# Reordering the start and the hub hand-over of an eight-core graph layer

## The chip, the cores and the metric

The kernel runs on all 8 cores of one Trainium2 chip, four samples on each core. A core has five engines, each with its own instruction queue that is worked off in order: TensorE (PE in the rows; its weight loads are PEld), VectorE (DVE), ScalarE (ACT), GpSimd (POOL) and SyncE (SP, which here only issues DMAs and waits). The engines wait for each other by semaphores. The metric is the device time in microseconds of the slowest core. Before the change three runs gave 73.14, 73.19 and 73.23 us, a median of 73.19.

## The reference

For each sample x (256 x 1024, normalised along the 1024 nodes) the layer is

```python
h = jnp.maximum(_layernorm(x, axis=-1), 0.0)
adj_top = _construct_adj(h, 8)      # hub graph: the 8 nodes after the best one by mean feature, and the diagonal
xr = jnp.swapaxes(h, 1, 2)
g = jax.nn.relu(_gc(xr, adj_top, W1, b1))
y = _gc(g, adj_top, W2, b2)         # _gc: (adj / degree) @ (x @ W.T + b)
return x + jnp.swapaxes(y, 1, 2)
```

W1 and W2 are both the 256 x 256 input called adj. The graph that `_construct_adj` builds joins every node to the same 8 "hub" nodes and to itself, so the multiplication by it needs no matrix: a node's row is its own product plus the sum over the hubs, and only the 8 hub columns are different.

## The kernel before

A core holds four samples n = 0..3, each cut into two tiles (n, k) of 128 features by 1024 nodes. The order of work is written out by hand, per engine; nothing is scheduled by a tool.

Start. SP issues the load of tile (0,0), then adj, then the other seven tiles (lines 333 to 338). TensorE makes the biases a column (`bias`), runs matmuls on an identity matrix whose results nobody reads (`warm`), transposes adj (`weights_raw`), warms again, and starts the first product (`gemm1`) of sample 0 with the unscaled weights. VectorE computes mean and variance of a tile (`bn_part` twice, `bn_end`), ScalarE the square root (`std_dev`), VectorE a Newton step (`norm`, or its five steps one by one in the loop at line 944), and ScalarE writes the normalised tile h with the ReLU (`h_tile`). Row maxima of adj become a power-of-two scale (`row_max` to `row_scale`); scaled weights are transposed (`weights`) and copied back (`weights_back`). A bound on the layer's values goes POOL, PE, VectorE, PE, VectorE (`bound`, `bound_row`, `bound_largest`, `bound_all`, `bound_copy`).

Middle. A column sum over h (`colsum`) ranks the nodes (`rank`), and register loads of the ranks let ScalarE and POOL fetch the hub columns of a first product (`gather`) once that product has been copied out of PSUM (`set_aside`). From the hub columns VectorE makes a bias (`bias1`), ScalarE the layer's g (`g_tile`), VectorE adds the hubs' share (`add_q`), and the hub columns of g are overwritten (`hub_value`, `set_hubs_f32`: half of them by ScalarE, half by POOL). Only then may the second product (`gemm2`) of sample 0 start.

End. `gemm2` for the four samples in turn, `output` on VectorE, stores from SP, a flag that decides on an (untaken) general path. `add_bias2(n, m)` adds the second bias to x ahead of `output(n, m)`; POOL does it for samples 0 and 1.

The three PSUM units `ps_ring[0..2]` are used in turn by the products; `PE_ORDER` (line 257) lists TensorE's steps with the unit as last number.

Of the kernel before, what the change touches and what calls it, by code (L numbers as in the profile page):

```python
# [7 lines left out]
def adjacency_gnn_kernel(nc, x, adj, b1, b2, out):  # L8
# [23 lines left out]
    KT = S // P  # L32
# [20 lines left out]
    with ctx:  # L53
# [192 lines left out]
        def when_flagged(eng, body, flag=None):  # L246
# [3 lines left out]
            with eng.If_ne(flag, 0):  # L250
                for n in range(B):
# [4 lines left out]

        PE_ORDER = (("bias",), ("warm", 6), ("weights_raw",), ("warm", 13),
# [73 lines left out]
        def _(sp):  # L331
# [21 lines left out]

            sp.wait_ge(s_stored, 16 * stores)

            def any_sp(n):
                for k in range(KT):
                    sp.dma_start(any_x[:, k], x[n, k * P:(k + 1) * P, :]).then_inc(a_x, 16)

                sp.wait_ge(a_dve, ITEMS * n + ITEMS)  # L360
                for k in range(KT):
                    sp.dma_start(out[n, k * P:(k + 1) * P, :], any_out[:, k]).then_inc(a_stored, 16)
                sp.wait_ge(a_stored, 16 * KT * (n + 1))

            when_flagged(sp, any_sp, flag)

        @block.gpsimd
        def _(pool):
# [103 lines left out]
            bound()  # L472
            w_split()
            add_bias2(0, 0)
            add_bias2(0, 1)
            scales()
            for n in range(1, B):
                for k in range(KT):
                    if n in PRODUCT1_F32:
                        continue  # L480
                    if n not in HI_ON_ACT:
                        h_high(n, k)
                    h_low(n, k)
# [3 lines left out]
            hubs += [hub_registers(pool, n) for n in (2, 3)]  # L487
            add_bias2(1, 0)
            add_bias2(1, 1)
            gather(pool, pool.tensor_copy, hubs[2], 2)  # L490
# [9 lines left out]
        def _(act):  # L500
# [7 lines left out]
            def weights_scaled():  # L508

                act.wait_ge(s_wscale, 1)  # L510
                for m in range(KT):
                    nc.scalar.activation(w_scaled[:, m], adj_sb[:, m], ACT.Copy, scale=setup[:, WSC, m:m + 1]
                                         ).then_inc(s_wscaled, 1)

            def weights_raw_back():

                act.wait_ge(w_raw_transposed, 1)
                nc.scalar.activation(w_raw[:, :, :].rearrange("p k s -> p (k s)"), ps_ring[2][:, 1], ACT.Copy
                                     ).then_inc(w_raw_ready, 1)

# [84 lines left out]
            std_dev(0, 0)  # L605
            weights_raw_back()
            h_tile(0, 0)
            std_dev(0, 1)
            weights_scaled()
            std_dev(1, 0)  # L610
            h_tile(0, 1)
            std_dev(1, 1)
            weights_back()
            h_tile(1, 0)
# [9 lines left out]
            h_tile(3, 1)  # L624
            h_high(3, 0)
            h_high(3, 1)
            colsum_back()
            set_aside(1, 0)
# [6 lines left out]
            g_tile(0, 1)  # L635
            g_tile(1, 0)
            g_tile(1, 1)
            set_hubs_f32(0, hubs0)
            g_high(1, 1)
# [33 lines left out]
        def _(dve):  # L673
# [44 lines left out]
            def bias_copy():  # L718

                dve.wait_ge(s_bias_rows, 1)  # L720
                V.tensor_copy(bias_t[:, :], ps_bias).then_inc(s_bias_t, 1)
                V.tensor_reduce(st(BABS).rearrange("p (m o) -> p m o", o=1),
                                ps_bias[:, 0:KT].rearrange("p (m o) -> p m o", o=1), AX.X, ALU.max,
                                apply_absolute_value=True).then_inc(s_b1abs, 1)

            def row_max():
# [77 lines left out]
            def norm(n, k):  # L804
                for step in (inverse_std, newton_a, newton_b, newton_c, shift):
                    step(n, k)
# [124 lines left out]
            identity()  # L931
            bias_copy()
            for hf in range(NH):
                bn_part(0, 0, hf)
            bn_end(0, 0)
            norm(0, 0)
            row_max()
            bn_part(0, 1, 0)
# [4 lines left out]
            row_inverse()  # L943
            for tile, then in zip(TILES[1:], TILES[2:]):
                bn_part(*then, 0)
                if then == TILES[2]:
                    row_scale()
                inverse_std(*tile)
# [17 lines left out]
            bias1(0)  # L966
            bias1(1)
            excess(0)
            hub_excess_of_mean(0)
            add_q(0, 0)  # L970
            set_aside(2, 1)
            add_q(0, 1)
            hub_value(0)
            set_aside(3, 0)
            bias1(2)
# [123 lines left out]
        def _(pe):  # L1099
            MM = nc.tensor.matmul  # L1100
            pe.wait_ge(consts, 3)
            pe.wait_ge(s_ident, NQ + 1)

# [117 lines left out]
            def flag():  # L1221
# [4 lines left out]
                MM(ps_flag, rows_used[0:last, :], flags[0:last, :], start=True, stop=True).then_inc(s_flagall, 1)  # L1226

            def warm(count):

                for _ in range(count):  # L1230
                    MM(ps_ring[2][:, 0, 0:P], ident[:, :], ident[:, :], start=True, stop=True)  # L1231

            for step in PE_ORDER:
                {"colsum": colsum, "gemm1_k0": gemm1_k0, "gemm1_k1": gemm1_k1, "gemm2": gemm2, "sums": sums,
                 "warm": warm, "weights": weights, "weights_raw": weights_raw, "bias": bias,
                 "bound_row": bound_row_of_all, "bound_all": bound_to_all, "flag": flag}[step[0]](*step[1:3])
# [67 lines left out]
```

## Time and profile before

| what | us |
|---|---|
| median of three runs | 73.19 |
| the profiled execution | 72.93 |
| its span on the slowest core (core 5) | 71.1 |
| spans of cores 0 to 7 | 70.9, 71.1, 71.0, 70.7, 71.1, 71.1, 69.5, 70.5 |
| PE, DVE, ACT, POOL busy on core 5 | 61.1, 54.2, 47.6, 33.5 |
| share of PE in the chain that ended last | 82% |

The profile is of one execution; the span runs from the first to the last instruction of a core, and the time of a run is 1.8 us longer than the longest span (72.93 against 71.1). A timeline row is: start, duration, engine, line, operation, tile written and tiles read, how many; in brackets how long the engine had been idle and what ended it. PE counts two records for one fp32 matmul. An instruction's start minus that of the one before it is what the earlier one costs the engine in a busy stretch, a little less than its duration, since neighbours overlap.

### The profile page before, as it was taken

The numbers are of one execution on the slowest core, as the hardware profiler recorded it, in microseconds if no ns is written. First come the engines' busy times: TensorE is split into PE (matmuls) and PEld (weight loads), VectorE is DVE, ScalarE is ACT, GpSimd is POOL, SyncE is SP. The second block draws the span as 40 slices with busy tenths as digits, with TensorE's granted clock in tenths as the row PEclk, the third lists the DMA queues.
The fourth block names the chain that finished last, engine by engine and source line by source line (L and its number), as shares of the span: only waits on it lengthen the run. The fifth ranks groups of instructions, "written<-read, shape, count | busy, mean of one in ns | idle before, by whom it ended". The sixth has DMA issues, their size and how long they took to land.

```text
span 71.1 us, 1183 instructions; the slowest of 8 cores (69.5 to 71.1 us)
## 1 busy us (share of the span) xinstructions
PE 61.1 (86%) x298; PEld 32.2 (45%) x298; DVE 54.2 (76%) x163; ACT 47.6 (67%) x92; POOL 33.5 (47%) x98
## 2 busy tenths in 40 slices
PE   0079999999999999999999977999999999999000
PEld 0079998454354333464444423444443444447000
DVE  4756999916999988459297999999999999476300
ACT  1701477719497869999889999999999995000000
POOL 5000004006967999999705981989738450000000
PEclk9999999999999999999999999999999999999965
DMA  0898999993000000000000000000606806786440
GB/s 10 297 252 237 270 302 313 378 309 136 9 0 9 0 0 0 0 0 0 0 9 0 0 0 9 0 0 0 286 9 249 341 5 279 311 342 248 173 145 0
DMA packets 3025, 8.76 MB, mean 123 GB/s; under 512 B 324, under 2 KB 840, under 8 KB 3016
## 3 DMA queue, kind: packets, MB, share of 16 engines
q1 hardware_dynamic: 2864, 8.52, 35.2%
q10 hardware_dynamic: 152, 0.13, 0.5%
q8 instruction: 4, 0.07, 0.5%
q14 instruction: 5, 0.04, 0.3%
HBM read 4.46 MB, written 4.19 MB: 122 GB/s over the span
## 4 chain that ended last, share of the span: by engine, by line
PE 82%; DMA 4%; DVE 2%; POOL 2%; issue 1%; ACTq 1%; POOLq 0%
PE ps_ring L1193 32%; PE ps_ring L1166 31%; PE ps_ring L1231 10%; PE ps_cs L1131 5%; DMA bias_rows<-b 4%; DVE g_f L862 2%; PE ps_ring L1110 1%; POOL hub_p L325 1%; PE ps_mv L1217 1%; ACTq L501 1%; POOL g_f L451 1%; DVE h_f L927 1%; PE ps_ring L1121 1%; PE ps_mv L1205 0%; PE ps_mv L1210 0%
## 5 line engine op out<-in xcount | busy, mean ns | idle before, releaser
L1193 PE MATMUL ps_ring<-g_split,w_t 128*128 128x512 f16 (+1 forms) x78 | 15.9, 363 | 0.0
L927 DVE SCALAR_TENSOR_TENSOR h_f<-ps_ring,sc,x_sb 128x512 f32<-128x512 f32 (+1 forms) x17 | 11.6, 714 | 2.1 <-PE ps_ring L1193 2.0
L1193 PEld LDWEIGHTS ps_ring<-g_split,w_t 128*128 128x128 f16 x78 | 7.6, 98 | 8.3 <-issue 0.6
L768 DVE BATCH_NORM_STATS2 stats<-x_sb 128x6 f32<-128x512 f32 x16 | 10.8, 682 | 0.0
L1166 PE MATMUL ps_ring<-h_split,w_t 128*128 128x512 f16 x48 | 10.5, 379 | 0.0
L543 ACT ACTIVATE h_f<-x_sb,nmr,rstd 128x1024 f32<-128x1024 f32 x8 | 9.9, 1237 | 0.3
L429 POOL TENSOR_TENSOR h_split<-h_f,h_split 128x1024 f16<-128x1024 f32 x4 | 8.5, 2134 | 0.2
L1193 PE MATMUL ps_ring<-g_f,w_t 128*128 128x512 f32 x16 | 7.1, 597 | 0.8 <-POOL g_f L451 0.8
L916 DVE SCALAR_TENSOR_TENSOR g_split<-g_f,q,g_split 128x1024 f16<-128x1024 f32 x6 | 7.5, 1280 | 0.2
L1166 PE MATMUL ps_ring<-h_f,w_t 128*128 128x512 f32 x16 | 7.7, 612 | 0.0
L576 ACT ACTIVATE g_f<-g_f,bq,sc 128x1024 f32<-128x1024 f32 x6 | 7.4, 1230 | 0.0
L1166 PE MATMUL ps_ring<-h_f,w_raw 128*128 128x512 f32 x16 | 7.2, 592 | 0.0
L1231 PE MATMUL ps_ring<-ident 128*128 128x128 f32 x38 | 7.2, 369 | 0.0
L1166 PEld LDWEIGHTS ps_ring<-h_split,w_t 128*128 128x128 f16 x48 | 4.7, 100 | 5.4 <-ACT g_f L561 0.2
L1231 PEld LDWEIGHTS ps_ring<-ident 128*128 128x128 f32 x38 | 6.9, 281 | 0.0
L325 POOL COPY hub_p<-g_f 128x2 f32 x24 | 5.4, 281 | 2.3 <-ACT g_f L561 1.6
L537 ACT ACTIVATE std<-meanvar,eps_t 128x1 f32<-128x1 f32 x8 | 2.3, 293 | 6.0 <-DVE meanvar L773 5.9
L469 POOL TENSOR_SCALAR x_sb<-x_sb,bias_t 128x1024 f32<-128x1024 f32 x4 | 4.9, 1222 | 2.6 <-issue 2.6
L602 ACT ACTIVATE g_split<-g_f,q 128x1024 f16<-128x1024 f32 x5 | 5.5, 1136 | 0.0
L561 ACT ACTIVATE g_f<-ps_ring 128x1024 f32<-128x1024 f32 x5 | 5.0, 1014 | 0.3 <-PE ps_ring L1166 0.3
L1193 PEld LDWEIGHTS ps_ring<-g_f,w_t 128*128 128x128 f32 x16 | 3.0, 190 | 4.6 <-issue 4.6
L402 POOL TENSOR_SCALAR setup<-setup 128x1 f32<-128x1 f32 x2 | 0.5, 264 | 9.2 <-DVE setup L746 9.2
(114 smaller groups left out, 85.7 us busy)
## 6 DMA issues: line engine op xcount, KB each, us to landing
x_sb<-x SPq DMA_DIRECT2D x8, 512.0 KB, 9.7
out<-h_f SPq DMA_DIRECT2D x6, 512.0 KB, 2.8
out<-h_f SPq DMA_DIRECT2D x3, 256.0 KB, 2.7
adj_sb<-adj SPq DMA_DIRECT2D x1, 256.0 KB, 4.3
out<-h_f SPq DMA_DIRECT2D x1, 128.0 KB, 2.7
out<-h_f ACTq DMA_DIRECT2D x1, 128.0 KB, 3.1
bias_rows<-b ACTq DMA_DIRECT2D x2, 1.0 KB
```

The costliest lines, as they stand in the source:

```text
L325: ins = copy(hub_p[:, n, :, t:t + 1], g_f32[:, n, :, bass.ds(v, 1)])
L429: pool.tensor_tensor(h_split[:, n, 1, k], h_f32[:, n, k], h_split[:, n, 0, k], ALU.subtract).then_inc(s_hlo[n][k], 1)
L543: nc.scalar.activation(h_f32[:, n, k], x_sb[:, n, k], ACT.Relu, bias=nmr[:, n, k:k + 1], scale=rstd[:, n, k:k + 1], accum_out=h_sum[:, k, ...
L561: nc.scalar.activation(g_f32[:, n, m], unit("gemm1", n, m)[:, :, :].rearrange("p a n -> p (a n)"), ACT.Copy).then_inc(s_aside[n][m], 1)
L576: nc.scalar.activation(g_f32[:, n, m], g_f32[:, n, m], ACT.Relu, bias=bq[:, n, m:m + 1], scale=product1_scale(n, m), accum_out=g_sum[:, n, ...
L602: nc.scalar.activation(g_split[:, n, 0, m], g_f32[:, n, m], ACT.Identity, bias=q8[:, n, m:m + 1]).then_inc(s_ghi[n][m], 1)
L768: c.mark(V.bn_stats(stats[:, n, k, hf], x_sb[:, n, k, hf * HALF:(hf + 1) * HALF]))
L916: V.scalar_tensor_tensor(g_split[:, n, 1, m], g_f32[:, n, m], q8[:, n, m:m + 1], g_split[:, n, 0, m], ALU.add, ALU.subtract).then_inc(s_gl ...
L927: V.scalar_tensor_tensor(result[:, n, m, cols], place(n, m, cols), sc2[:, m:m + 1], x_sb[:, n, m, cols], ALU.mult, ALU.add).then_inc(s_o[n ...
L1166: ins = MM(unit("gemm1", n, m)[:, hf], w[:, m * P:(m + 1) * P], src[:, hf * HALF:(hf + 1) * HALF], start=k == 0 and z == 0, stop=k == KT - ...
L1193: ins = MM(place(n, m, cols), w[:, m * P:(m + 1) * P], src[:, cols], start=z == 0, stop=z == len(terms) - 1)
L1231: MM(ps_ring[2][:, 0, 0:P], ident[:, :], ident[:, :], start=True, stop=True)
```

## The change

Six edits, all of order and of the engine that does a step:

1. TensorE: eight matmuls on the small constant `onehot` (64 x 64) run first, without waiting for the identity; then 10 warm-ups, the transposes of adj, the bias, and 5 warm-ups (before: bias, 6, transposes, 13).
2. The copy of the transposed raw weights out of PSUM goes from ScalarE to VectorE, behind `norm(0, 0)`. `bias_copy` goes from the head of VectorE's work to just ahead of `bn_part(1, 0, 0)`. `norm(0, 1)` runs in one piece ahead of the second half of the statistics of tile (1,0), not interleaved with it.
3. ScalarE: `h_tile(0, 1)` stands ahead of `std_dev(1, 0)`, and `weights_back` between `std_dev(1, 0)` and `std_dev(1, 1)`; `colsum_back` stands between the two `h_high`.
4. POOL: `add_bias2` of sample 0 stands ahead of `w_split`, that of sample 1 behind `scales` (before: behind the register loads of the hubs).
5. VectorE: `bias1(1)` stands behind `add_q(0, 0)`, and `set_aside(2, 1)` behind `hub_value(0)`. ScalarE: `set_hubs_f32(0)` stands ahead of `g_tile(1, 1)`.
6. SP: the last wait for the stores stands behind the branch on the flag.

```diff
-        PE_ORDER = (("bias",), ("warm", 6), ("weights_raw",), ("warm", 13),
+        PE_ORDER = (("warm_early", 8), ("warm", 10), ("weights_raw",), ("bias",), ("warm", 5),
...
+            def warm_early(count):
+
+                for _ in range(count):
+                    MM(ps_ring[2][0:64, 0, 0:64], onehot[:, :], onehot[:, :], start=True, stop=True)
...
             def warm(count):
 
+                pe.wait_ge(s_ident, NQ + 1)
...
+            def weights_raw_back():
+
+                dve.wait_ge(w_raw_transposed, 1)
+                V.tensor_copy(w_raw[:, :, :].rearrange("p k s -> p (k s)"), ps_ring[2][:, 1]).then_inc(w_raw_ready, 1)
...
             bound()
-            w_split()
             add_bias2(0, 0)
             add_bias2(0, 1)
+            w_split()
             scales()
+            for k in range(KT):
+                add_bias2(1, k)
...
             std_dev(0, 0)
-            weights_raw_back()
             h_tile(0, 0)
             std_dev(0, 1)
             weights_scaled()
+            h_tile(0, 1)
             std_dev(1, 0)
-            h_tile(0, 1)
+            weights_back()
             std_dev(1, 1)
-            weights_back()
...
             h_high(3, 0)
+            colsum_back()
             h_high(3, 1)
-            colsum_back()
...
             g_tile(1, 0)
+            set_hubs_f32(0, hubs0)
             g_tile(1, 1)
-            set_hubs_f32(0, hubs0)
...
-            sp.wait_ge(s_stored, 16 * stores)
-
             def any_sp(n):
+
+                sp.wait_ge(s_stored, 16 * stores)
...
             when_flagged(sp, any_sp, flag)
+
+            sp.wait_ge(s_stored, 16 * stores)
```

VectorE at the start, the difference from the last steps of `norm(0, 0)` to the statistics of tile (0,1); `w_raw` are the raw weights, `setup` the scales, `nrm`, `rstd` and `nmr` the steps of `norm`:

```order
 L796 TENSOR_SCALAR rstd<-nrm 128x1 [waits dve_norm_chain]
 L801 TENSOR_SCALAR nmr<-meanvar,rstd 128x1 [waits dve_norm_chain]
+L724 COPY w_raw<-ps_ring 128x512 [waits w_raw_transposed]
 L729 TENSOR_REDUCE setup<-adj_sb 128x2 [waits in_adj]
 L768 BN_STATS stats<-x_sb 128x6 [waits x_in0_1]
```

The new copy waits for TensorE's transposes, and the row maxima and the statistics of tile (0,1) are queued behind it.

A little later on VectorE, from the reciprocal of the row powers to the statistics of tile (1,1):

```order
 L742 RECIPROCAL setup<-setup 128x2 [waits dve_setup_chain]
+L716 COPY bias_t<-ps_mv 128x4 [waits biases_transposed]
+L717 TENSOR_REDUCE setup<-ps_mv 128x2
 L768 BN_STATS stats<-x_sb 128x6 [waits x_in1_0]
 L746 TENSOR_SCALAR setup<-setup 128x2 [waits dve_setup_chain]
 L781 RECIPROCAL nrm<-std 128x1 [waits std_ready]
 L786 TENSOR_SCALAR nrm<-meanvar,nrm 128x1 [waits dve_norm_chain,var_ready]
-L768 BN_STATS stats<-x_sb 128x6
-L791 TENSOR_SCALAR nrm<-nrm 128x1 [waits dve_norm_chain]
-L773 BN_AGGR meanvar<-stats 128x2 [waits dve_chain]
```

The bias copies stand here now, and the steps of `norm(0, 1)` are no longer filled with statistics of tile (1,0), which follow them.

VectorE at the hubs, from the first `add_q` to the second `set_aside`; L862 is `set_aside(2, 1)` and then `set_aside(3, 0)`, L886 is `hub_value(0)`:

```order
 L902 TENSOR_SCALAR g_f<-g_f,q 128x1024 [waits g_ready0_0,q8_ready]
-L862 COPY g_f<-ps_ring 128x1024 [waits gemm1_done]
+L849 TENSOR_REDUCE hub_sum<-hub_p 128x2 [waits hub_products_gathered1,scales_ready]
+L853 TENSOR_SCALAR bq<-hub_sum,sc,b1p 128x1 [waits hub_sum_ready]
+L853 TENSOR_SCALAR bq<-hub_sum,sc,b1p 128x1
 L902 TENSOR_SCALAR g_f<-g_f,q 128x1024 [waits g_ready0_1,q8_ready]
 L886 TENSOR_SCALAR u<-g_sum,d_sum 128x1 [waits g_ready0_0,dve_hub_value_chain]
 L886 TENSOR_SCALAR u<-g_sum,d_sum 128x1 [waits g_ready0_1]
-L862 COPY g_f<-ps_ring 128x1024 [waits gemm1_done]
+L862 COPY g_f<-ps_ring 128x1024 [waits gemm1_done] x2
```

`set_aside(2, 1)` has moved behind `bias1(1)`, the second `add_q` and `hub_value(0)`.

## Rows read from the trace of the kernel before

**Rows 1.** Timeline of PE, core 5: start us, duration us, then the instruction.
```profile
4.22 2.93 PE L1231 MATMUL ps_ring<-ident 128*128 128x128 f32 x12
...
7.79 4.24 PE L1231 MATMUL ps_ring<-ident 128*128 128x128 f32 x26
11.87 3.60 PE L1166 MATMUL ps_ring<-h_f,w_raw 128*128 128x512 f32 x8
...
43.08 7.10 PE L1193 MATMUL ps_ring<-g_f,w_t 128*128 128x512 f32 x16 [0.83 <-POOL g_f L451]
```

**Rows 2.** Timeline of DVE, core 5, the start.
```profile
4.33 0.16 DVE L721 COPY bias_t<-ps_mv 128x4 f32<-128x4 f32 x1 [0.81 <-PE ps_mv L1210]
...
4.59 1.29 DVE L768 BATCH_NORM_STATS2 stats<-x_sb 128x6 f32<-128x512 f32 x2
...
6.54 0.16 DVE L781 RECIPROCAL nrm<-std 128x1 f32<-128x1 f32 x1 [0.43 <-ACT std L537]
...
7.69 0.68 DVE L729 TENSOR_REDUCE setup<-adj_sb 128x2 f32<-128x512 f32 x1
...
9.92 0.67 DVE L768 BATCH_NORM_STATS2 stats<-x_sb 128x6 f32<-128x512 f32 x1
...
16.05 0.28 DVE L750 TENSOR_REDUCE bound_row<-ps_mv 1x1 f32<-1x128 f32 x1 [1.60 <-PE ps_mv L1200]
16.26 0.67 DVE L768 BATCH_NORM_STATS2 stats<-x_sb 128x6 f32<-128x512 f32 x1
```

**Rows 3.** Timeline of ACT, core 5: the last `h_tile` and its sum.
```profile
27.11 1.23 ACT L543 ACTIVATE h_f<-x_sb,nmr,rstd 128x1024 f32<-128x1024 f32 x1
28.24 0.19 ACT L543 ACTIVATION_READ_ACCUMULATOR h_f<-x_sb,nmr,rstd 128x1 f32 x1
```

**Rows 4.** Timeline of DVE, core 5, the hub work.
```profile
36.20 0.16 DVE L849 TENSOR_REDUCE hub_sum<-hub_p 128x2 f32<-128x16 f32 x1
...
36.77 0.48 DVE L869 TENSOR_SCALAR gt<-hub_p,sc_raw,bq 128x8 f32<-128x8 f32 x2
...
38.16 1.60 DVE L902 TENSOR_SCALAR g_f<-g_f,q 128x1024 f32<-128x1024 f32 x1 [0.17 <-ACT g_f L576]
39.69 1.21 DVE L862 COPY g_f<-ps_ring 128x1024 f32<-128x1024 f32 x1
40.81 0.74 DVE L902 TENSOR_SCALAR g_f<-g_f,q 128x1024 f32<-128x1024 f32 x1
41.48 0.32 DVE L886 TENSOR_SCALAR u<-g_sum,d_sum 128x1 f32<-128x1 f32 x2
```

**Rows 5.** Timeline of POOL, core 5: the last three `h_low`, `add_bias2` of sample 1.
```profile
27.73 6.32 POOL L429 TENSOR_TENSOR h_split<-h_f,h_split 128x1024 f16<-128x1024 f32 x3
...
38.10 2.65 POOL L469 TENSOR_SCALAR x_sb<-x_sb,bias_t 128x1024 f32<-128x1024 f32 x2 [2.62 <-issue]
```

**Rows 6.** Loads of x, core 5, all eight (issue of the first at 0.75).
```profile
DMA to landing us min/median/max: 3.5/9.7/13.3
```

**Rows 7.** Timeline of DVE, core 0, the start.
```profile
6.75 1.29 DVE L768 BATCH_NORM_STATS2 stats<-x_sb 128x6 f32<-128x512 f32 x2 [1.27 <-DMA x_sb<-x]
...
14.84 0.15 DVE L781 RECIPROCAL nrm<-std 128x1 f32<-128x1 f32 x1
...
16.63 0.67 DVE L768 BATCH_NORM_STATS2 stats<-x_sb 128x6 f32<-128x512 f32 x1
```

**Rows 8.** Timeline of DVE, core 3: the first statistics.
```profile
5.43 1.29 DVE L768 BATCH_NORM_STATS2 stats<-x_sb 128x6 f32<-128x512 f32 x2
```

**Rows 9.** Timeline of PE, core 6: the second warm-up.
```profile
7.86 3.12 PE L1231 MATMUL ps_ring<-ident 128*128 128x128 f32 x26
```

**Rows 10.** Busy time by stretch, core 5: stretch, length, then PE, PEld, DVE, ACT, POOL.
```profile
43.10:66.00 22.90, 22.87 (x96) 10.55 (x96) 20.39 (x34) 16.63 (x30) 10.19 (x42) 1.00 0.41 161
```

**Rows 11.** Instructions of the program's end (L53), core 5; durations in ns.
```profile
L53 SPq DRAIN  x1: 7/7/7, 69.8 to 69.8; - x1
L53 DVEq DRAIN  x1: 22/22/22, 70.9 to 70.9; - x1
```

More of the change, by code:

```diff
@@ L487, in _ @@
             hubs += [hub_registers(pool, n) for n in (2, 3)]
-            add_bias2(1, 0)
-            add_bias2(1, 1)
             gather(pool, pool.tensor_copy, hubs[2], 2)
@@ L513, in weights_scaled @@
                                          ).then_inc(s_wscaled, 1)
[L515 to L519, printed above, removed]
             def weights_back():
@@ L931, in _ @@
             identity()
-            bias_copy()
             for hf in range(NH):
@@ L936, in _ @@
             norm(0, 0)
+            weights_raw_back()
             row_max()
@@ L943, in _ @@
             row_inverse()
-            for tile, then in zip(TILES[1:], TILES[2:]):
+            bias_copy()
+            bn_part(1, 0, 0)
+            row_scale()
+            norm(0, 1)
+            bn_part(1, 0, 1)
+            bn_end(1, 0)
+            for tile, then in zip(TILES[2:], TILES[3:]):
                 bn_part(*then, 0)
-                if then == TILES[2]:
-                    row_scale()
                 inverse_std(*tile)
@@ L966, in _ @@
             bias1(0)
-            bias1(1)
             excess(0)
@@ L970, in _ @@
             add_q(0, 0)
-            set_aside(2, 1)
+            bias1(1)
             add_q(0, 1)
             hub_value(0)
+            set_aside(2, 1)
             set_aside(3, 0)
@@ L1101, in _ @@
             pe.wait_ge(consts, 3)
-            pe.wait_ge(s_ident, NQ + 1)
             def weights_raw():
@@ L1234, in _ @@
                 {"colsum": colsum, "gemm1_k0": gemm1_k0, "gemm1_k1": gemm1_k1, "gemm2": gemm2, "sums": sums,
-                 "warm": warm, "weights": weights, "weights_raw": weights_raw, "bias": bias,
+                 "warm": warm, "warm_early": warm_early, "weights": weights, "weights_raw": weights_raw, "bias": bias,
                  "bound_row": bound_row_of_all, "bound_all": bound_to_all, "flag": flag}[step[0]](*step[1:3])
```

## The prediction, as it was put on record

> **What bounds the kernel now.** I read the chain of waits first: it names TensorE for 82% of the span, and a reader would conclude that whatever starts TensorE earlier gains. I then read TensorE's timeline [rows 1]. Nineteen warm-up matmuls and four transposes stand before the first product, which starts at 11.87; from there TensorE runs with hardly a gap until `gemm2` at 43.08, ahead of which it idles 0.83. From 43.10 to 66.00 it is busy for 22.87 of 22.90 us [rows 10], so what comes behind 43.08 moves with it: 28.0 us to the end of the span at 71.1.
>
> The third view, VectorE's timeline, corrects the first. I call the start of the statistics of tile (2,0) **the gate**: 16.26 on core 5, held up by 1.60 us of waiting for TensorE [rows 2]. On core 0 the gate is at 16.63 with no such wait [rows 7]. From the gate VectorE works without help from TensorE's pace: the last h is complete at 28.43 [rows 3], 12.2 behind it, and `gemm2` starts 26.8 behind it. So TensorE's lateness at the start costs 1.6 us on core 5 and nothing on core 0, where VectorE is the limit already. The change frees TensorE and loads VectorE; the question is where the gate goes.
>
> **TensorE's start.** The warm-ups behind the transposes fall from 13 to 5. At 0.12 us a record (26 in 3.12 [rows 9]) that takes 16 records or 1.9 us out, and the bias wait no longer stands first. The first product then starts when h(0,0) is there: about 8.9 on core 5 (norm done at 7.4, below, and 1.32 for `h_tile`, 27.11 to 28.43 [rows 3]), against 11.87. That is 2 to 3 us earlier. It is kept only as far as TensorE's later waits allow, and two of them hang on the gate: `bound_all` waits for VectorE's bound, which is computed behind the gate, and the last column sum waits for the last h.
>
> **VectorE's start.** Core 5, step by step. The first load lands at about 4.25 (0.75 and 3.5, the shortest landing, which I take to be the first load's [rows 6]); VectorE no longer waits for the bias, so statistics start at 4.3, not 4.59. Statistics, root and `norm(0, 0)` take 3.1 (4.59 to 7.69 [rows 2]): 7.4. New is the copy of the raw weights: half of the 1.21 for 1024 columns out of PSUM [rows 4], 0.6: 8.0. Row maxima, statistics of (0,1) and the row powers: 2.2 (7.69 to 9.92): 10.2. The bias copies, moved here: 0.26 (4.33 to 4.59): 10.5. First half of the statistics of (1,0) with the scale: 0.67: 11.15. `norm(0, 1)` in one piece, no longer filled: 1.15 (6.54 to 7.69): 12.3. Now ScalarE comes in between, since `h_tile(0, 1)` stands ahead of the root of (1,0): 1.32, so 13.7, and the root with its hand-overs 0.43 (the idle time ahead of 6.54): 14.1. VectorE has less than that to do meanwhile. From the reciprocal of (1,0) to the gate: 1.8 (14.84 to 16.63 on core 0 [rows 7]). **Gate at 15.9, or 11.6 behind the first load.** Before, the same way without the wait took 10.1 (4.59 to 16.26 less 1.60), and 9.9 on core 0 (6.75 to 16.63). So VectorE's way is some 1.5 to 1.7 longer, and no wait is left that could absorb it.
>
> By core: the early load of core 5 gives 15.9 (before 16.26: a gain of 0.4). On core 3 statistics begin at 5.43 [rows 8]: 17.0. On core 0 the load lands at 6.75 [rows 7]: 18.4, 1.7 later than its 16.63. The time is that of the slowest core, so late loads, hidden before, now count.
>
> **The raw copy's own wait.** VectorE now waits for the transposes, which stand behind 8 + 10 matmuls. The small ones fill the time until the identity at about 3.5 (an estimate: VectorE builds it just ahead of the bias copy, with 0.81 idle between [rows 2]). The 10 are 20 records, at 0.24 us each (2.93 for 12 [rows 1]) 4.9, at 0.12 2.4; the transposes add 0.5 to 1.0: done between 6.4 and 9.4. VectorE arrives at 7.4 on core 5: it waits 0 to 2.0, and I take 0.5; on core 3 it arrives at 8.5 and waits 0 to 0.9, on core 0 not at all. Row maxima and everything to the gate are queued behind it.
>
> On core 5 26 records in 4.24 are 9 slow and 17 fast ones: the pace doubled near 10.0, 6 us behind the first matmul; on core 6, which began like core 5, it had doubled by 7.86 [rows 1, 9]. The Trainium skill ("TensorE: Matmul & The Clock Gate", Part 1) says that the clock is released by time spent in activity, not by a count of matmuls; by that rule beginning 2.5 us earlier moves core 5's doubling to about 7.5, the transposes would be done near 8.5, and the wait is 1.1 instead of 0.5. The trace agrees only in part: two cores that began alike doubled more than 2 us apart.
>
> **The hubs.** `gemm2` waits for POOL's `set_hubs_f32(0)`, which in POOL's queue stands behind the gather of sample 2, and this waits for `set_aside(2, 1)`. That copy ends at 40.90 and `gemm2` starts at 43.08, 2.2 later. The change puts `set_aside(2, 1)` behind `bias1(1)`, the second `add_q` and `hub_value(0)`. From the first `add_q` to the copy it took 1.53 (38.16 to 39.69); now 0.67 + 0.57 + 0.67 + 0.25 = 2.15: `add_q` 0.67 (40.81 to 41.48), `bias1` 0.57 (36.20 to 36.77), `hub_value` 0.32 less an overlap [rows 4]. In this the first `add_q` has lost 0.86, because POOL's bias additions no longer run beside it (1.60 beside them, 0.74 without [rows 4, 5]). **+0.6.** Moving ScalarE's `set_hubs_f32(0)` ahead gains nothing, POOL's half being later.
>
> **The rest.** `colsum_back` between the two `h_high`: ScalarE's work up to the hub gather is the same in sum; I bound it by -0.3 and +0.3 (a wait for the ranking's first result, or an earlier ranking) and take 0. The bias additions of sample 1 ahead of the splits of h push these 2.65 back [rows 5]; the last ends at 34.05, and TensorE needs it in the last of its 48 split matmuls, some 2 us before 42.25, so 5 us of cover hide it; without them up to 2.65. The bias additions of sample 0 run while POOL waits: 0. SP's wait behind the branch: SP is done at 69.8, VectorE at 70.9 [rows 11]; SP could give back 0.2 at most, and not on the path: 0.
>
> **Sum.** Gate to `gemm2` becomes 26.8 + 0.6 = 27.4, the rest stays 28.0. Core 5: -0.4 + 0.5 + 0.6 = +0.7. Core 3's load: 17.0 + 27.4 + 28.0 = 72.4. Core 0: 70.9 + 1.7 + 0.6 = 73.2. The slowest ends at 72.4 if no load is as late as core 0's, at 73.2 if one is: 1.3 to 2.1 more than 71.1. I take 1.5, nearer to the first, because one landing of eight is thin evidence. On the profiled execution's 72.93 that is **74.4 us**; the median shown is 0.26 above that execution, which I leave inside the range.
>
> **Rivals.**
> *Faster: TensorE's start decides.* The mechanism is the early product: if VectorE's way to the gate is shorter than I sum (statistics or loads earlier, the copy overlapped), the whole 1.60 wait of core 5 goes. It decides once the gate falls below 15.65 on every core (16.26 less the 0.6 of the hubs); with the gate at 14.4 the gain is 1.9 - 0.6 = 1.3: 71.6. For it speaks the chain of waits, nearly all TensorE; against it core 0's gate, which waited for nothing. 17%.
> *No change.* All loads land as on core 5, the transposes are early: 0.6 - 0.4 = +0.2, 73.1 to 73.2. Against it: first statistics at 5.43 and 6.75 on other cores. 9%.
> *Slower, by the transposes.* TensorE stays slow up to them on a core with an early load: gate 15.9 + 2.0 = 17.9, 71.1 + 1.6 + 0.6 = 73.3, so 75.1. For it: core 5 was slow for 6 us. 14%.
> *My forecast*, slower by VectorE's way and the hubs: 60%, by itself 73.5 to 75.2.
>
> About 0.2% (0.15 us) is what a measurement can tell from no change. Faster 0.17, same 0.09, slower 0.74. The range 73.0 to 75.4 leaves out most of the first rival and the upper tail (a load later than core 0's, with 0.3 at the column sums).
>
> **What would show it.** In the changed profile: the first product near 9 to 10; VectorE's gate at 16 to 18 and no wait for `bound_row` ahead of it; a wait of TensorE at `bound_all` and at the last column sum; `set_aside(2, 1)` starting 2.1 behind the first `add_q`, which takes 0.74; TensorE idle for more than 0.83 before `gemm2`. I am wrong if the gate comes before 15.6 on the slowest core, if `gemm2` starts within 26.8 of the gate, or if loads no longer order the cores.

## The result, and the profile after

The changed kernel takes 73.75 us (median of 16 runs, 73.28 to 74.33); the kernel before took 73.21 beside it (16 runs). The ratio is 1.0069, 95% interval 1.0041 to 1.0097: slower by 0.5 us, where 1.65% was forecast. A ratio is taken from fast runs alone, those in which no half of the cores lags at a lower clock, while a median counts every run, so the two part where many runs were slow (experiments 4 and 6). The profiled execution took 73.92 us; its spans on cores 0 to 7 are 71.7, 71.8, 70.0, 71.3, 70.2, 71.7, 72.1 and 71.1.

The chain of waits on the slowest core, core 6, from the page (shares of the span):

```profile
PE 49%; DVE 20%; ACT 9%; DMA 8%; issue 5%; POOL 2%; POOLq 0%; DVEq 0%; ACTq 0%
```

TensorE had 82% of it before. Now the chain runs from the first load through VectorE, which comes ahead of TensorE at the start. VectorE on that core, its timeline from the first load to the gate:

```profile
6.53 1.29 DVE L768 BATCH_NORM_STATS2 stats<-x_sb 128x6 f32<-128x512 f32 x2 [3.01 <-DMA x_sb<-x]
...
9.63 0.68 DVE L724 COPY w_raw<-ps_ring 128x512 f32<-128x512 f32 x1
10.23 0.68 DVE L729 TENSOR_REDUCE setup<-adj_sb 128x2 f32<-128x512 f32 x1
...
12.36 0.14 DVE L716 COPY bias_t<-ps_mv 128x4 f32<-128x4 f32 x1
...
12.48 0.68 DVE L768 BATCH_NORM_STATS2 stats<-x_sb 128x6 f32<-128x512 f32 x1
...
14.28 0.68 DVE L768 BATCH_NORM_STATS2 stats<-x_sb 128x6 f32<-128x512 f32 x1
...
15.96 0.16 DVE L781 RECIPROCAL nrm<-std 128x1 f32<-128x1 f32 x1 [0.19 <-ACT std L533]
...
17.57 0.27 DVE L750 TENSOR_REDUCE bound_row<-ps_mv 1x1 f32<-1x128 f32 x1
17.77 0.67 DVE L768 BATCH_NORM_STATS2 stats<-x_sb 128x6 f32<-128x512 f32 x1
```

The wait for TensorE ahead of `bound_row` (1.60 in [rows 2]) is gone; the load is awaited instead, and from there VectorE works almost without a pause. The gate (the start of the statistics of tile (2,0)) is at 17.77, 11.24 behind the load (17.77 less 6.53). Cores 3 and 5 have 11.22 and 11.23; cores 0 and 2 have 11.34 and 11.45. Cores 1 and 7, with loads at 4.51 and 4.10, wait 0.92 and 1.22 for the transposes, and core 4 waits 0.35 for the second load.

TensorE on core 6 (timeline): the first product, `bound_all`, and `gemm2`.

```profile
11.23 3.67 PE L1169 MATMUL ps_ring<-h_f,w_raw 128*128 128x512 f32 x8 [1.24 <-ACT h_f L539]
...
20.33 0.38 PE L1208 MATMUL ps_mv<-bound_row,ones 1*128 1x2 f32 x2 [0.77 <-DVE bound_row L759]
...
44.88 7.11 PE L1196 MATMUL ps_ring<-g_f,w_t 128*128 128x512 f32 x16 [1.27 <-POOL g_f L453]
```

`gemm2` is 27.11 behind the gate, on all eight cores within 0.02; before it was 26.71 to 26.82. TensorE idles 1.27 ahead of it (0.83 in [rows 1]). Of the two waits that were forecast for TensorE on the way, the one at `bound_all` came (0.77); at the last column sum the timeline shows none. The way there, core 6, VectorE's hub work:

```profile
36.56 0.17 DVE L849 TENSOR_REDUCE hub_sum<-hub_p 128x2 f32<-128x16 f32 x1 [1.75 <-ACT hub_p L627]
...
39.52 0.76 DVE L902 TENSOR_SCALAR g_f<-g_f,q 128x1024 f32<-128x1024 f32 x1 [0.96 <-ACT g_f L572]
40.18 0.16 DVE L849 TENSOR_REDUCE hub_sum<-hub_p 128x2 f32<-128x16 f32 x1
...
41.66 2.34 DVE L862 COPY g_f<-ps_ring 128x1024 f32<-128x1024 f32 x2
```

`set_aside(2, 1)` starts 2.14 behind the first `add_q`, as forecast (2.15); the `add_q` takes 0.76 where [rows 4] has 1.60. What the forecast did not have is VectorE's idle 0.96 for ScalarE ahead of it. Nor did it have a gain behind the copy: POOL's gather of sample 2, first in the kernel before (core 5), then in the changed kernel (core 6).

```profile
41.13 1.32 POOL L325 COPY hub_p<-g_f 128x2 f32 x8 [0.38 <-DVE g_f L862]
```

```profile
43.11 1.05 POOL L325 COPY hub_p<-g_f 128x2 f32 x8 [4.75 <-DVE g_f L862]
```

In the kernel before the second `add_q` (40.81, [rows 4]) runs beside it, here none does. From the start of the copy to `gemm2` it is 3.22 (44.88 less 41.66) instead of 3.39 (43.08 less 39.69).

The end: spans and clock of two cores, and below them the last outputs of cores 0 and 6 on VectorE.

```profile
core 0: 71.7 us, clock 0.981
...
core 6: 72.1 us, clock 1.000
```

```profile
65.40 1.73 DVE L927 SCALAR_TENSOR_TENSOR h_f<-ps_ring,sc,x_sb 128x512 f32<-128x512 f32 x3 [0.62 <-PE ps_ring L1196]
```

```profile
66.57 1.72 DVE L927 SCALAR_TENSOR_TENSOR h_f<-ps_ring,sc,x_sb 128x512 f32<-128x512 f32 x3 [0.61 <-PE ps_ring L1196]
```

From `gemm2` to the last output it is 23.41 or 23.42 us on every core of both kernels. From there to the end of the span it is 4.57 on core 0 (71.7 less 67.13), 3.81 on core 6: this end, the last store and what follows it, varies by core. So the 28.0 of the forecast is 23.4 and an end of 4.6; on the core that set the time it was 27.2. Core 1 comes second (71.8) with an early load, by its wait of 0.92 and an end of 4.5, so the loads order the cores only in part.

### The profile page after: what moved, and what is told of

Its sections match the earlier page's. It is cut to its first block, busy times and chain, and to the rows that moved or that the text cites. A ratio compares the mean times of both kernels' runs of the same rounds, so it can differ in the third digit from the quotient of the medians.

```text
span 72.1 us, 1199 instructions; the slowest of 8 cores (70.0 to 72.1 us)
## 1 busy us (share of the span) xinstructions
PE 62.3 (86%) x306; PEld 32.1 (45%) x306; DVE 54.5 (76%) x164; ACT 47.0 (65%) x91; POOL 32.7 (45%) x98
## 4 chain that ended last, share of the span: by engine, by line
PE 49%; DVE 20%; ACT 9%; DMA 8%; issue 5%; POOL 2%; POOLq 0%; DVEq 0%; ACTq 0%
PE ps_ring L1196 32%; PE ps_ring L1169 12%; DMA x_sb<-x 8%; DVE stats L768 7%; PE ps_cs L1134 6%; ACT fv L527 2%; ACT h_f L539 2%; ACT g_f L572 2%; DVE g_f L862 2%; ACT g_f L557 1%; ACT h_split L545 1%; POOL hub_p L325 1%; DVE nrm L786 1%; DVE nmr L801 1%; DVE rstd L796 1%
## 5 line engine op out<-in xcount | busy, mean ns | idle before, releaser
L927 DVE SCALAR_TENSOR_TENSOR h_f<-ps_ring,sc,x_sb 128x512 f32<-128x512 f32 (+1 forms) x17 | 11.6, 713 | 2.1 <-PE ps_ring L1196 2.0
L325 POOL COPY hub_p<-g_f 128x2 f32 x24 | 4.9, 262 | 6.2 <-DVE g_f L862 4.7
L1240 PE MATMUL ps_ring<-ident 128*128 128x128 f32 x30 | 5.9, 377 | 0.1
L1240 PEld LDWEIGHTS ps_ring<-ident 128*128 128x128 f32 x30 | 5.5, 284 | 0.3 <-DVE rows_used L709 0.3
L1169 PEld LDWEIGHTS ps_ring<-h_f,w_raw 128*128 128x128 f32 x16 | 2.9, 190 | 5.0 <-issue 3.6
```

The lines of the kernel that those rows point to most:

```text
L325: ins = copy(hub_p[:, n, :, t:t + 1], g_f32[:, n, :, bass.ds(v, 1)])
L927: V.scalar_tensor_tensor(result[:, n, m, cols], place(n, m, cols), sc2[:, m:m + 1], x_sb[:, n, m, cols], ALU.mult, ALU.add).then_inc(s_o[n ...
L1169: ins = MM(unit("gemm1", n, m)[:, hf], w[:, m * P:(m + 1) * P], src[:, hf * HALF:(hf + 1) * HALF], start=k == 0 and z == 0, stop=k == KT - ...
```

## Experiments

All are timed against the kernel before; by the interval shown for it, the changed kernel stands at 1.0069. Where the intervals of two kernels do not overlap, they differ beyond the noise; in experiments 6 and 7 the first interval still touches that of the changed kernel (1.0041 to 1.0097), and the gain rests on the traces. "Gate to `gemm2`" is given as read on all cores.

**1. VectorE's start, longer by one copy.** A second raw copy into a place not read, ahead of the true one:

```diff
+                V.tensor_copy(g_f32[:, 3, 0, 0:HALF], ps_ring[2][:, 1])
                 V.tensor_copy(w_raw[:, :, :].rearrange("p k s -> p (k s)"), ps_ring[2][:, 1]).then_inc(w_raw_ready, 1)
```

> The changed kernel with the raw copy on VectorE done twice (the second result is never read), so that one more instruction of 0.65 us stands on VectorE's way ahead of the gate. My theory: gate = first load + 11.8, the time grows by 0.6 to 74.3, ratio to the kernel before 1.014 to 1.017. Rival 'VectorE's start is off the path': gate later, time unmoved, 73.75, ratio 1.007.

Measured: 74.29 us, ratio 1.0171 (1.0111 to 1.0230). Five cores have the gate 11.82 to 11.84 behind the load, 0.6 more; `gemm2` stays at 27.1 behind it. The other three first wait 0.49 to 1.16 for the transposes, and one of them, core 2 with its load at 4.24, is the slowest of this run (72.6). The median is 0.54 above that of the changed kernel, so VectorE's way at the start is on the path.

**2. The raw copy taken off VectorE** and back to ScalarE; its definition moves along (not shown).

```diff
             norm(0, 0)
-            weights_raw_back()
             row_max()
...
             std_dev(0, 0)
+            weights_raw_back()
             h_tile(0, 0)
```

> The changed kernel with the copy of the transposed raw weights back on ScalarE, between the root and h of tile (0,0), all else as changed. My theory: VectorE's way to the gate loses the copy, gate = first load + 10.5 to 10.6 (11.2 less 0.6 to 0.7), on every core, and VectorE's wait for the transposes goes; gemm2 27.1 behind the gate as before; 73.0 to 73.2 us, ratio 0.997 to 1.000. Rival 'TensorE's early start decides': h(0,0) now waits on ScalarE for the transposes, the first product is later by up to 1 us, and the time stays or grows: 73.7 to 74.3, ratio 1.007 to 1.015.

Measured: 73.74 us, 1.0087 (1.0051 to 1.0123): no gain. That is the rival's number, but not its mechanism. VectorE on core 0 in this run:

```profile
8.24 0.68 DVE L732 TENSOR_REDUCE setup<-adj_sb 128x2 f32<-128x512 f32 x1
9.27 0.69 DVE L771 BATCH_NORM_STATS2 stats<-x_sb 128x6 f32<-128x512 f32 x1 [0.35 <-DMA x_sb<-x]
...
16.21 0.67 DVE L771 BATCH_NORM_STATS2 stats<-x_sb 128x6 f32<-128x512 f32 x1
```

```profile
16.87 0.21 DVE L789 TENSOR_SCALAR nrm<-meanvar,nrm 128x1 f32<-128x1 f32 x1 [0.52 <-DVE nrm L784]
```

Two things take the 0.6 back. VectorE now arrives early at tile (0,1) and waits for its load: the gate is 11.03 to 11.07 behind the first load on four cores, 11.5 to 11.7 on three, and only on core 6, with the latest load, 10.63. And an idle 0.52 returns (second fence, core 1 of the same run) ahead of the second norm step of tile (1,1). It stands in the kernel before on every core, at the same step, and in none of the changed kernel. `gemm2` is 27.5 behind the gate instead of 27.1. The first product is later on cores with an early load, as the rival has it (5.25 behind the load on core 0, 4.71 in the changed kernel), but on its way to the gate VectorE waits for no product.

**3. That idle half microsecond.** One tiny VectorE instruction more, in the kernel before:

```diff
             identity()
+            V.memset(g_f32[:, 3, 0, 0:1], 0.0)
             bias_copy()
```

> The kernel before with one tiny VectorE instruction more (a memset of one column that nobody reads, ahead of the bias copies, where VectorE idles). Theory 'place in the program': the 0.53 us that VectorE idles ahead of the second norm step of tile (1,1) belongs to a place in VectorE's instruction stream; one instruction more moves the place behind a long instruction, as the raw copy on VectorE did; the idle time goes, gemm2 comes 26.4 behind the gate instead of 26.8, the time falls by 0.4 to 72.8, ratio 0.994 to 0.996. Rival 'it belongs to that step' (a wait or a neighbour on another engine): the idle time stays, ratio 1.000.

Measured: 72.72 us, 0.9947 (0.9907 to 0.9987), and `gemm2` 26.38 to 26.41 behind the gate. The idle time is gone on all cores; core 0 of the kernel before, then of this one:

```profile
17.90 0.21 DVE L786 TENSOR_SCALAR nrm<-meanvar,nrm 128x1 f32<-128x1 f32 x1 [0.53 <-DVE nrm L781]
```

```profile
17.08 0.21 DVE L786 TENSOR_SCALAR nrm<-meanvar,nrm 128x1 f32<-128x1 f32 x1
```

It hangs on the place in VectorE's instruction stream, not on the step. Where the 0.4 goes through is less simple than I wrote. VectorE waits longer for TensorE's column sums (1.47 on core 0, before 1.00), so the ranking gains nothing; POOL, following the earlier h, finishes its bias additions sooner, and the first `add_q` beside them takes 1.18 instead of the 1.60 of [rows 4]. The Trainium skill ("Runtime: NRT & Kernel Launch", Instruction fetch mechanics) says that an engine's instructions are fetched in blocks while it runs, and that crossing into the next block is mostly hidden. An exposed fetch would fit these runs, but no row here shows one at that time: in the six kernels of this document that have the idle time the next transfer of instructions begins 0.64 to 1.34 us behind its end, on every core, and none runs in it. The cause is argued, the dependence on place is shown.

**4. The start of VectorE and ScalarE as before**, with the new start of TensorE and the new hubs: experiment 2, and

```diff
-            bn_part(1, 0, 0)
-            row_scale()
-            norm(0, 1)
-            bn_part(1, 0, 1)
-            bn_end(1, 0)
-            for tile, then in zip(TILES[2:], TILES[3:]):
+            for tile, then in zip(TILES[1:], TILES[2:]):
                 bn_part(*then, 0)
+                if then == TILES[2]:
+                    row_scale()
...
+            std_dev(1, 0)
             h_tile(0, 1)
-            std_dev(1, 0)
+            std_dev(1, 1)
             weights_back()
-            std_dev(1, 1)
```

> The changed kernel with the raw copy on ScalarE, the steps of norm(0,1) filled with statistics of (1,0) again, the root of (1,0) ahead of h(0,1) and weights_back behind the root of (1,1): the start of VectorE and ScalarE as before the change, TensorE's start and the hubs as changed. My theory: gate = first load + 9.9 to 10.2 with no wait of TensorE in it; gemm2 27.1 behind; 72.5 to 72.8 us, ratio 0.990 to 0.995. Rival 'the norm and root order costs nothing': as with the raw copy alone, gate = first load + 10.5, 73.1, ratio 0.998. Rival 'TensorE's start decides': no gain, ratio 1.007.

Measured: 73.07 us, 0.9988 (0.9945 to 1.0031), 0.6 below the changed kernel by the ratios, although the idle 0.52 is back (`gemm2` 27.5 behind the gate). The gate is 10.48 to 11.51 behind the load, in part by waits for later loads (0.3 to 1.2 each); these I had not expected, and so the 72.5 to 72.8 is not reached. The longer start of VectorE then costs about 1.0, an estimate: these 0.6, measured, and the 0.4 that the idle time takes.

**5. TensorE's start alone**, in the kernel before: `PE_ORDER` and the wait for the identity as changed, the bias copies behind `row_inverse()`.

> The kernel before with TensorE's start alone as changed (eight small matmuls, 10 warm-ups, the transposes, the bias, 5 warm-ups; the bias copies on VectorE ahead of the statistics of (1,0)); the raw copy stays on ScalarE, the middle is as before. My theory: the waits for the bias and for bound_row go from VectorE, the first product starts at 9 to 11, the gate is set by VectorE and the loads, 10.0 to 10.8 behind the first load; the 0.53 of idle time stays, gemm2 26.8 behind the gate; cores with a late first load gain nothing, so 72.8 to 73.2, ratio 0.994 to 1.000. Rival of the prediction, 'TensorE's start decides': the whole earlier start counts, 71.6 to 72.0, ratio 0.978 to 0.984. Rival 'it never mattered': ratio 1.000.

Measured: 72.28 us, 0.9891 (0.9845 to 0.9938): more than I expected, less than the rival. VectorE and TensorE on core 6, the slowest of this run:

```profile
6.31 1.29 DVE L768 BATCH_NORM_STATS2 stats<-x_sb 128x6 f32<-128x512 f32 x2 [2.80 <-DMA x_sb<-x]
...
16.13 0.27 DVE L750 TENSOR_REDUCE bound_row<-ps_mv 1x1 f32<-1x128 f32 x1
16.33 0.67 DVE L768 BATCH_NORM_STATS2 stats<-x_sb 128x6 f32<-128x512 f32 x1
```

```profile
11.01 3.67 PE L1165 MATMUL ps_ring<-h_f,w_raw 128*128 128x512 f32 x8 [1.48 <-ACT h_f L543]
```

No wait of VectorE for TensorE is left, and TensorE waits 1.48 for h. The gate is 10.02 behind this late load; the spans fall from between 69.5 and 71.1 to between 69.1 and 70.3. I had let the slowest core keep its 28.0 behind `gemm2`; this one has 27.2 (70.3 less 43.13).

**6. The hubs and POOL's additions, alone and undone.** First edit 5 undone in the changed kernel, ScalarE's half first:

```diff
             g_tile(1, 0)
+            g_tile(1, 1)
             set_hubs_f32(0, hubs0)
-            g_tile(1, 1)
...
             bias1(0)
+            bias1(1)
...
             add_q(0, 0)
-            bias1(1)
+            set_aside(2, 1)
             add_q(0, 1)
             hub_value(0)
-            set_aside(2, 1)
```

> The changed kernel with edit 5 undone alone: bias1(1) behind bias1(0), set_aside(2,1) between the two add_q of sample 0, ScalarE's set_hubs_f32(0) behind g_tile(1,1). My theory (VectorE's longer way from the first load to the gate, and the later set_aside(2,1), cost; a stall that went and the uncontended add_q give back): the gate stays at first load + 11.2, set_aside(2,1) starts 0.67 behind the first add_q, not 2.14, and gemm2 comes 25.8 to 26.0 behind the gate, not 27.1, where TensorE's own products end; 72.5 to 72.7 us, ratio to the kernel before 0.990 to 0.993. Rival 'the hubs lose what the start gains': the time only returns to that of before, 73.2, ratio 1.000. Rival 'the tail decides': gemm2 earlier, span end unmoved, 73.7, ratio 1.007.

Measured: 73.03 us, 1.0016 (0.9976 to 1.0057); `gemm2` 26.5 behind the gate, 0.61 less. That is the 0.6 of the forecast, and the rival's time; the 25.8 to 26.0 that I expected is not reached, because of a wait I had not seen. VectorE, core 0:

```profile
36.67 0.46 DVE L853 TENSOR_SCALAR bq<-hub_sum,sc_raw,b1p 128x1 f32<-128x1 f32 x2
38.35 0.17 DVE L849 TENSOR_REDUCE hub_sum<-hub_p 128x2 f32<-128x16 f32 x1 [1.23 <-POOL hub_p L325]
...
40.10 0.75 DVE L902 TENSOR_SCALAR g_f<-g_f,q 128x1024 f32<-128x1024 f32 x1
40.77 1.22 DVE L862 COPY g_f<-ps_ring 128x1024 f32<-128x1024 f32 x1
```

`bias1(1)` waits 1.23 for POOL's gather, which POOL reaches late: its splits of h stand behind the bias additions of sample 1. With `bias1(1)` ahead of `add_q` all hub work waits. So the 0.6 is met by another sum than the forecast's: the copy starts 23.09 behind the gate instead of 23.89, 0.80 earlier, and POOL's gather behind it, again beside an `add_q`, takes 0.27 longer than the 1.05 of the changed kernel:

```profile
42.22 1.32 POOL L325 COPY hub_p<-g_f 128x2 f32 x8 [3.97 <-DVE g_f L862]
```

The two parts alone in the kernel before:

> The kernel before with edit 4 alone (POOL adds the output biases of samples 0 and 1 early). My theory after the run with edit 5 undone: POOL's splits of h and with them its gather of the hubs of sample 1 come 2.2 later, and bias1(1), which in this order stands ahead of the first add_q, waits 1.2 for it; the first add_q takes 0.75 instead of 1.60; gemm2 26.9 to 27.0 behind the gate instead of 26.8, ratio 1.001 to 1.004. Rival, the prediction's reading that 5 us of cover hide the later splits: the contention goes, nothing else is late, gemm2 26.0 behind the gate, ratio 0.988 to 0.990.

> The kernel before with edit 5 alone (bias1(1) behind the first add_q, set_aside(2,1) behind hub_value(0), ScalarE's set_hubs_f32(0) ahead of g_tile(1,1)). My theory: set_aside(2,1) stands behind two add_q that still run beside POOL's bias additions (1.5 to 1.6 each): it starts 3.0 to 3.9 behind the first add_q instead of 1.53; gemm2 28.0 to 28.8 behind the gate instead of 26.8; 74.4 to 75.2 us, ratio 1.015 to 1.027. By the prediction's term alone (0.6): 73.8, ratio 1.008. Rival 'the hubs are covered': 73.2, ratio 1.000.

Measured: POOL's additions alone 73.09 us, 0.9963 (0.9914 to 1.0011), `gemm2` 26.9 behind the gate: the first `add_q` is 0.95 later (22.84 against 21.9 behind the gate) and 0.85 shorter, and that is level. The hub order alone 75.90 us (six runs, 74.51 to 76.39), 1.0239 (1.0129 to 1.0349). VectorE and TensorE there, core 0, and from the page, in 40 slices of 1.84 us, the clock that TensorE was granted, in tenths:

```profile
38.48 1.59 DVE L902 TENSOR_SCALAR g_f<-g_f,q 128x1024 f32<-128x1024 f32 x1 [0.60 <-ACT g_f L576]
...
40.55 1.05 DVE L902 TENSOR_SCALAR g_f<-g_f,q 128x1024 f32<-128x1024 f32 x1
...
41.76 2.34 DVE L862 COPY g_f<-ps_ring 128x1024 f32<-128x1024 f32 x2
```

```profile
44.98 8.70 PE L1193 MATMUL ps_ring<-g_f,w_t 128*128 128x512 f32 x16 [2.41 <-POOL g_f L451]
```

```profile
PEclk9999999999999999999999996599999999999995
```

Both `add_q` run beside POOL's additions and stand ahead of the copy that releases POOL: `gemm2` is 28.4 behind the gate on six cores (27.4 on the two where the first `add_q` took 0.75; there POOL's first addition, begun 0.02 before it, took 1.67 instead of 1.12). That is 1.6 us of the loss. The rest is the clock: on core 0, the slowest, it reads 0.50 (the lower of its two levels, 1.2 of 2.4 GHz) from 45 to 48, behind the idle 2.41, and `gemm2` takes 8.70 us instead of 7.11. The other cores with such an idle time (2.38 to 2.46) kept the clock in this execution. In five of the six runs some core has a mean clock of 0.964 to 0.966; the sixth took 74.51. So the hub order needs POOL's early additions; these do not need the hub order, which costs 0.6 behind the gate with them, too. The Trainium skill ("SBUF — State Buffer", two separate sides) says that VectorE, in its two-port modes, and POOL share a pair of ports, held by one of them for a whole instruction; 0.75 alone and 1.59 beside POOL agree with that, and so do the two cores on which POOL's addition is the longer one.

**7. The ranking's read-back.** `colsum_back` behind both `h_high` again:

```diff
             h_high(3, 0)
-            colsum_back()
             h_high(3, 1)
+            colsum_back()
```

> The changed kernel with colsum_back behind both h_high of sample 3 again. My theory: ScalarE no longer waits 0.28 for the ranking's first result, its set_aside(1,0) is 0.3 earlier, and with it TensorE's product (2,1), ScalarE's g of sample 0 and the first add_q; gemm2 26.8 behind the gate instead of 27.1; 73.4, ratio 1.001 to 1.005. Rival 'the earlier ranking is worth more': the hub gather is later and gemm2 27.1 to 27.6 behind the gate, ratio 1.007 to 1.013.

Measured: 73.32 us, 1.0021 (0.9990 to 1.0052), `gemm2` 26.79 behind the gate, 0.32 less. ScalarE's timeline shows why, the changed kernel's core 6 first, then core 1 of this one:

```profile
30.74 1.58 ACT L527 ACTIVATE fv<-ps_cs 4x256 f32<-4x256 f32 x4 [0.28 <-DVE best_q L814]
32.23 1.04 ACT L545 ACTIVATE h_split<-h_f 128x1024 f16<-128x1024 f32 x1
33.29 1.94 ACT L557 ACTIVATE g_f<-ps_ring 128x1024 f32<-128x1024 f32 x2
```

```profile
29.24 1.99 ACT L545 ACTIVATE h_split<-h_f 128x1024 f16<-128x1024 f32 x2
31.13 1.56 ACT L527 ACTIVATE fv<-ps_cs 4x256 f32<-4x256 f32 x4
32.72 1.94 ACT L557 ACTIVATE g_f<-ps_ring 128x1024 f32<-128x1024 f32 x2
```

Placed early, the read-back waits 0.28 for the ranking's first result, with `set_aside(1, 0)` queued behind it: 15.52 behind the gate (33.29 less 17.77) instead of 15.13 (32.72 less 17.59). By the order of the units TensorE needs that one for a product of sample 2, and ScalarE waits for sample 2's product ahead of g (0.71 in the changed kernel, 0.23 here). The earlier ranking helps nobody: ScalarE's gather stands behind the same copies.

**8. `set_aside(2, 1)` in the hole.**

```diff
+            set_aside(2, 1)
             add_q(0, 0)
             bias1(1)
             add_q(0, 1)
             hub_value(0)
-            set_aside(2, 1)
```

> The changed kernel with set_aside(2,1) moved ahead of the first add_q of sample 0, into VectorE's wait of 0.95 for g of sample 0. My theory (gemm2 waits for POOL's hub columns, POOL for its gather of sample 2, this for set_aside(2,1)): the copy starts 2.8 to 3.1 earlier, the first add_q is 0.1 to 0.3 later, POOL's gather is done before the hub values, and gemm2 starts as soon as the hub columns are set, 1.1 to 1.3 earlier, 25.9 to 26.1 behind the gate, where TensorE's products end; 72.5 to 72.7 us, ratio 0.990 to 0.994. Rival 'product (2,1) is not there yet': VectorE waits for it ahead of add_q, and the gain is under 0.5, ratio 1.000 to 1.007.

Measured: 72.69 us, 0.9921 (0.9885 to 0.9958); `gemm2` 25.68 behind the gate. TensorE, core 1, goes from the split products to `gemm2` without a gap:

```profile
39.70 4.48 PE L1169 MATMUL ps_ring<-h_split,w_t 128*128 128x512 f16 x20
44.01 4.46 PE L1196 MATMUL ps_ring<-g_f,w_t 128*128 128x512 f32 x10
```

**9. All together:** 8, the start of 4 and the spare memset of 3; and the same with 7.

> The changed kernel with set_aside(2,1) ahead of the first add_q, the start of VectorE and ScalarE as before the change (raw copy on ScalarE, norm(0,1) filled, the roots ahead of h) and one spare memset that moves VectorE's idle 0.53 away. My theory adds the measured parts: gate = first load + 10.0 to 10.9 instead of 11.2 (the later loads now end some waits), gemm2 25.7 behind the gate; 71.8 to 72.2, ratio 0.981 to 0.987. Rival 'the parts do not add, the loads set the start': 72.5 to 72.7 as with set_aside(2,1) alone, ratio 0.990 to 0.994.

> As the kernel with the old start, set_aside(2,1) first and the spare memset, and colsum_back behind both h_high. My theory: TensorE's product (2,1) is released 0.3 earlier by ScalarE's set_aside(1,0), gemm2 25.4 behind the gate where TensorE's products end; 71.5 to 72.0, ratio 0.977 to 0.983, 0.3 below the kernel without it. Rival 'the later ranking is late for the hubs': gemm2 25.7 to 26.2 behind the gate, no gain.

Measured: 71.68 us, 0.9819 (0.9775 to 0.9863), which beats both kernels; and 71.93, 0.9838 (0.9782 to 0.9895), no further gain that these runs can tell, although `gemm2` is 25.51 behind the gate on seven cores instead of 25.83. In the first the chain of waits is TensorE's and the loads' again:

```profile
PE 65%; DMA 11%; DVE 7%; ACT 7%; SPq 1%; issue 1%; DVEq 0%
```

Its spans are 69.0 to 69.5 though `gemm2` starts between 40.91 and 41.64: in this execution what is early ends with a longer store. The missing 0.3 of the second kernel is not there but in TensorE's next product, core 5 of both:

```profile
48.69 5.34 PE L1196 MATMUL ps_ring<-g_split,w_t 128*128 128x512 f16 x24
```

```profile
48.79 5.34 PE L1196 MATMUL ps_ring<-g_split,w_t 128*128 128x512 f16 x24 [0.36 <-POOL g_split L464]
```

It waits for POOL's copies of sample 1's hub columns and starts 32.9 behind the gate in both. From `gemm2` to the last output it is 23.81 to 23.85 on those seven cores instead of 23.53, so the last output stays 49.4 behind the gate. The next limit is POOL's; nothing was run against it.

## Why the prediction was right in sign and wrong in size

- **The bound and the gate: right.** VectorE's start decides (experiments 1 and 4), TensorE's waits moved to h, and the latest load set the time of the profiled execution, though an early-loading core came within 0.3 of it. The chain of waits before, 82% TensorE, was read rightly with caution: TensorE's start alone does gain 0.8 us (experiment 5), so the "faster" rival had a real mechanism, and the edits beside it took it back and more.
- **VectorE's way: 11.24, not 11.6.** The copy cost 0.60 (9.63 to 10.23) and `norm(0, 1)` in one piece 1.14 to 1.15, as summed. Too large were the bias copies (0.12, 12.36 to 12.48, instead of 0.26), the row steps (2.13, 10.23 to 12.36, instead of 2.2) and h with the root (1.68, 14.28 to 15.96, instead of 1.75); the rest of the 0.4 is my rounding up at each step.
- **Gate to `gemm2`: 27.11, not 27.4; two terms missing, one mis-sized.** From the first `add_q` to the copy it is 2.14 instead of 1.53: the forecast's 0.6, with the first `add_q` rightly taken as a term inside it. Missed was the idle 0.53 of the kernel before, which I had carried along inside the 26.8 and which the raw copy on VectorE happened to shift away: -0.4 (experiments 2 and 3), a piece of luck. Missed too was POOL's gather, shorter without an `add_q` beside it: -0.17. Mis-sized was `colsum_back`, taken as 0: +0.32, just outside my +0.3 (experiment 7). Together 26.8 + 0.6 - 0.4 + 0.3 - 0.2 = 27.1. Undoing the hubs gives 0.61 as well, but by other parts (experiment 6).
- **The tail: the step that failed most.** "The rest stays 28.0" was core 5's number. It is 23.4 to the last output and an end of 3.7 to 4.8 that depends on the core; on the late-loading core that set the time of the profiled execution it is 27.2. With the measured 11.24, 27.11 and 27.2 the latest load, 6.53, gives 72.1, the span measured; by my terms (11.6, 27.4, 28.0) it gives 73.5. Of the excess of 1.4, 0.8 is this term, 0.4 the way to the gate and 0.3 the way to `gemm2`. My 73.2 for core 0's load was summed from core 0's own span and so had its own 27.5 behind `gemm2`; moved to a load at 6.53 it is 73.0, and of its excess of 0.9 the tail is 0.3. Having taken the middle between two loads I forecast 72.6 and 74.4: that the span came out only 0.5 too long is luck, since an earlier load was put in for the late one.
- **POOL's additions at 0: right in sum, wrong in reason.** I named TensorE as the only one that the later splits could delay, with 5 us of cover. POOL's own gather is late too, and `bias1(1)` behind `add_q` is what hides it (experiment 6).
- **The raw copy's wait, 0 to 2.0:** it came on early-loading cores alone (0.92, 1.22), the transposes being done between 7.1 and 8.6, and these cores did not set the time of the profiled execution. In experiment 1 such a core did (1.16 on core 2), so I would not call it harmless.

Rough sum of the parts, from the ratios: TensorE's start -0.8; the start of VectorE and ScalarE +0.6 (with the idle time shifted away); the hub order, POOL's additions given, +0.4; `colsum_back` +0.35. That makes +0.55; measured +0.5. Each part is uncertain by some 0.2 to 0.35 us, the first is measured in the kernel before and the others in the changed one, and POOL's additions and SP's wait (edit 6, not run alone) are taken as 0: an agreement this close is partly luck.

## To carry to other kernels

Before a stretch that "stays as it is" is carried over as one number, split it at the last point that is the same on every core: what varies behind it belongs to the core, not to the kernel. A step moved into an engine's queue is priced by what stands behind it there, and a moved copy by who is released by it: the best edit here was one line that put the releasing copy into an idle gap. What a hand-over gains is kept only up to the next one (0.32 ahead of `gemm2`, lost again at POOL's next copies in experiment 9). When one core of many sets the time, add each core's own lateness to the new path, not the slowest sum of before.

## What the hardware showed beside that

- An idle 0.52 to 0.53 us of VectorE at one step, alike on all eight cores, appears and goes with the number of instructions ahead of it (in the six kernels with as many as the one before, in none of the eight with one or two more); one memset that nobody reads made a 73 us kernel 0.5% faster.
- The pace of identical warm-ups differs by core: the 20 records that begin at 3.56 or 3.57 take 3.07 us on one core and 4.57 on another of the same run (cores 0 and 1 in experiment 4). The granted clock in the profile does not show it: it reads 1.00 on both from 1.5 to 8.5.
- TensorE can lose its clock behind an idle time: after 2.41 us of it the granted clock read 0.50 for about 3 us on one core of experiment 6 (hub order alone) and `gemm2` took 8.70 us instead of 7.11; the five other cores that idled as long (2.38 to 2.46) kept it.
- POOL's gather of eight hub columns takes 1.04 or 1.05 us alone and 1.32 to 1.82 beside VectorE's `add_q` (core 0 of all fourteen kernels).
- The first load lands between 3.9 and 7.1 us, the latest on core 0, 1, 3, 4, 5, 6 or 7 as the run goes, so a kernel without slack behind it takes the spread of the loads into its time.
- The span ends 3.55 to 4.95 us behind the last output, with the same work left. In the profiled execution of the fastest kernel the cores' spans lie within 0.5 us although their last outputs lie 0.7 apart; in its other five runs the spans lie 0.4 to 1.2 apart.
